# One row-maximum instruction and one exponential for each pair of score tiles, where each tile had its own

## The chip, the cores and the metric

The kernel runs on one core of a Trainium2 chip. The metric is the device time of one execution in microseconds (us), as the median of the runs shown. One further execution was recorded by the hardware profiler, and every row below is from that one.

The engines are PE (matrix multiplication; its weight loads are listed apart as PEld), DVE (vector work), ACT (activation functions), POOL (general work and indirect transfers) and SP (which issues transfers). Each runs its own list of instructions in order, and they wait for each other on semaphores.

## The reference

`x` is 8 batches of 512 tokens of width 128. The result is `x` plus a differential attention of the normalised `x` plus a mixture of experts of the normalised `x`.

```
xn = layernorm(x)
scores = einsum('bqhif,bkhif->ibhqk', q, k) * 8 ** -0.5      # 8 heads, 2 maps, 8 features
atts = softmax(scores); att = atts[0] - diff_weight * atts[1]
o = att @ v; o = o * rsqrt(mean(o * o) + eps) * norm_w
attn = (o @ Wo.T + bo) * (1 - diff_weight)
gates = sigmoid(xn @ Wg); vals, idx = top_k(gates, 2); vals = vals / vals.sum()
ffn = (shared_expert(xn) + sum of the two chosen experts, weighted by vals) / 3
out = x + attn + ffn                                          # expert: silu(x W1) * (x W3) @ W2
```

## The kernel before

**Slots.** The attention has 8 batches x 16 (head, map) pairs x 4 blocks of 128 queries, which is 512 score tiles of 128 x 512. Four tiles make a slot, so there are 128 slots, 16 to a batch. All engines walk the same loop over slots, and inside it over `k = 0..3`, the four tiles. Semaphores are the only order between engines.

**Each score is made twice.** For the softmax's row maximum, `score_max` (L982 to L993) writes a tile with queries on the partitions into a bank of PSUM called S, and DVE's `row_max` (L744 to L751) reduces it to 128 maxima. The maxima are split into two parts by `max_parts`, transposed, and brought by transfers into the operand `qop`. Then `score_exp` (L995 to L1012) writes the same scores with keys on the partitions, less the maximum, into a bank called ST, and ACT's `exp_tile` (L581 to L586) writes the exponential to `probs`. `weigh` (L1014) multiplies the four probability tiles of the slot before with the values, into bank O. `row_max` runs `LEAD = 11` slots ahead of `exp_tile`.

**Banks.** There are two S banks and two ST banks. Tile `n` uses bank `n % 2`. In the first 11 slots, when there is no `score_exp` yet, `score_max` uses all four, and in the last 11 `score_exp` does. PE waits before it writes a bank until the reader of tile `n - 2` is done (L986 to L989, L1002 to L1009). The three banks F serve everything else; a product that takes a bank F waits until its last reader is done (`claim`, L902).

**Order on PE in a slot.** `score_exp` and `score_max` of k = 0 and of k = 1, then `weigh` of the slot before, then what `other` puts in this slot (a transpose, a projection, or the q, k or v of a coming batch), then k = 2 and k = 3, then the experts: `down` of a token tile that was started in the slot before, and `up` of a token tile that starts here. 55 token tiles (16 of the shared expert, 39 of the routed ones) start in slots 10 to 114. In what follows a U slot holds an `up` alone, a D slot a `down`; five slots hold both. Of slots 10 to 115 all but slot 42 hold one or both.

**Order on DVE in a D slot.** `row_max` of k = 0, `gate_u` (L768: the activation's second half, which frees a bank F), `row_max` of k = 1, `gate_hid` (L776: writes `hid`, which `down` waits for), `row_max` of k = 2, then for some slots a small step (`residue_q`, `residue_k` or `add_proj`, which free the bank F that `down` claims next), `row_max` of k = 3.

Of the kernel before, what the change touches and what calls it, by code (L numbers as in the profile page):

```python
# [5 lines left out]
def differential_attention_moe_block(  # L6
# [11 lines left out]
    f32 = mybir.dt.float32  # L18
# [8 lines left out]
    P = 128  # L27
# [37 lines left out]
    FILL0, FILLS, FILL_ROWS = 2, 13, 6  # L65
    RING4 = 4 * (SLOTS - LEAD)
    W = D + 1
# [21 lines left out]
    with ctx:  # L89
# [85 lines left out]

        S = [pb(f"S{i}") for i in range(2)]
        ST = [pb(f"ST{i}") for i in range(2)]
        O = pb("O")
        F = [pb(f"F{i}") for i in range(3)]

        def st_bank(n):
            return ST[n % 2] if n < RING4 or n % 4 < 2 else S[n % 2]

        def s_bank(n):
            return S[n % 2] if n >= 4 * LEAD or n % 4 < 2 else ST[n % 2]

# [158 lines left out]
        def _(gp):  # L345
# [128 lines left out]
            for slot in range(-LEAD, SLOTS + POST):  # L474
                b, s = slot // QUADS, slot % QUADS
                x = norm_at(slot)
                if x is not None:
                    ln_pow(x)
                    normalise(x)
                    add_bias(x)  # L480
                if s == 2 and 1 <= b:
                    unpack(b - 1, 3)
                if s == 3 and 1 <= b:
                    rms_pow(b - 1)
                if s in (6, 10, 14) and 0 <= b < BATCH:
                    unpack(b, (s - 6) // 4)
                for n in range(R_STEPS):
                    if R_POOL.get(n) == slot:
                        route(n)
                if slot >= SCAT0:  # L490
                    for i in range(3):
                        if scat < TOPK * NT:
                            gp.wait_ge(s_mx, 4 * (slot + LEAD) + 1 + i)
                            scatter(scat)
                            scat += 1
                for i in (1, 0):
                    r = routed(tile_at(slot - 3 - i))
                    if r is not None:
                        scatter_y(r, i)

        @block.scalar
        def _(act):
# [77 lines left out]

            def exp_tile(slot, k):  # L581
                n = 4 * slot + k
                act.wait_ge(s_st, n + 1)
                if n >= NP:
                    act.wait_ge(s_av, slot - 1)
                A(probs[:, n % NP, :], st_bank(n)[:, :], ACT.Exp, scale=SCALE).then_inc(s_p, 1)  # L586

# [22 lines left out]
            for slot in range(-LEAD, SLOTS + POST):  # L610
# [7 lines left out]
                for k in range(4):  # L618
                    if 0 <= slot < SLOTS:
                        exp_tile(slot, k)  # L620
                    if k == 1:
# [31 lines left out]
        def _(dve):  # L653
# [89 lines left out]

            def row_max(slot, k):  # L744
                n = 4 * slot + k
                q, hf = slot % QUADS, slot // 8 % 2
                dve.wait_ge(s_s, n + 1)
                if slot % 8 == 0 and k == 0 and slot >= 16:
                    dve.wait_ge(s_ms, 3 * (slot // 8 - 1))
                V.reduce_max(rowmax[hf][:, 1 - k % 2, q // 2 % HC, (2 * q + k // 2) % QT:(2 * q + k // 2) % QT + 1],  # L750
                             s_bank(n)[:, :], AX).then_inc(s_mx, 1)  # L751

            def max_parts(n, i):
                hf = n % 2
                m = rowmax[hf][:, :, :, :].rearrange("p i c t -> p t i c")
                if i == 0:
                    dve.wait_ge(s_mx, 32 * (n + 1))
                    if n >= 2:
# [94 lines left out]
            for slot in range(-LEAD, SLOTS + POST):  # L853
# [8 lines left out]
                for k in range(4):  # L862
                    if slot + LEAD < SLOTS:
                        row_max(slot + LEAD, k)
                    for n in range(R_STEPS):
# [32 lines left out]
        def _(pe):  # L898
# [83 lines left out]
            def score_max(slot, k):  # L982
                n = 4 * slot + k
                b, q, hf = slot // QUADS, slot % QUADS, slot // 8 % 2
                if slot % 8 == 0 and k == 0:
                    pe.wait_ge(s_lay[hf], 16 * 8 * (b + 1))  # L986
                if n >= 4 * LEAD + 2:
                    pe.wait_ge(s_mx, n - 1)
                elif n >= 4:  # L989
                    pe.wait_ge(s_mx, n - 3)  # L990
                c, t, at = q // 2, (2 * q + k // 2) % QT, (1 - k % 2) * BAND
                mm(s_bank(n)[:, :], qop[b % 2][at:at + TERMS, c, t * P:(t + 1) * P], kop[b % 2][at:at + TERMS, c, :],  # L992
                   start=True, stop=True, tile_position=(at, 0)).then_inc(s_s, 1)  # L993

            def score_exp(slot, k):  # L995
                n = 4 * slot + k
                b, q, hf = slot // QUADS, slot % QUADS, slot // 8 % 2
                if slot % 8 == 0 and k == 0:
                    pe.wait_ge(s_ml[hf], 64 * (b + 1))
                    if b == 0:  # L1000
                        pe.wait_ge(s_kone, 64)
                if n >= RING4 + 4:  # L1002
                    pe.wait_ge(s_p, n - 3)
                elif n >= RING4 + 2:
                    pe.wait_ge(s_mx, 4 * SLOTS)
                elif n >= 2:
                    pe.wait_ge(s_p, n - 1)
                else:
                    pe.wait_ge(s_mx, 4 * LEAD - 1 + n)  # L1009
                c, t, at = 2 * (q // 4) + k // 2, q % 4, k % 2 * BAND  # L1010
                mm(st_bank(n)[:, :], kop[b % 2][at:at + BAND, c, t * P:(t + 1) * P], qop[b % 2][at:at + BAND, c, :],  # L1011
                   start=True, stop=True, tile_position=(at, 0)).then_inc(s_st, 1)  # L1012

            def weigh(slot):  # L1014
# [7 lines left out]
                for j in range(4):  # L1022
                    n = 4 * slot + j
                    pe.wait_ge(s_p, n + 1)
                    last = mm(O[VW * j:VW * (j + 1), :], vop[b % 2][:, t, (4 * g + j) // MAPS, :], probs[:, n % NP, :],  # L1025
# [145 lines left out]
```

## Time and profile before

| | |
|---|---|
| median of 3 runs | 678.97 us (677.84 to 679.62) |
| the profiled execution | 684.87 us |
| its span, first to last instruction | 683.0 us |
| PE busy | 626.8 us, 92% |
| DVE busy | 478.1 us, 70% |
| ACT busy | 401.5 us, 59% |
| POOL busy | 243.6 us, 36% |

The busy shares are means over stages that have different limits. The profile models the ends of matrix products, so a busy PE is not PE at its peak. Idle time of an engine counts only where something waits for what that engine does next.

### The profile page before, as it was taken

How to read it: one execution, taken by the hardware profiler on the slowest of the kernel's cores; microseconds unless marked ns; L12 is line 12 of the kernel's file. 1: busy time of each engine (PE TensorE's matmuls, PEld its weight loads, DVE VectorE, ACT ScalarE, POOL GpSimd, SP SyncE). 2: the span in 40 equal slices, each digit the busy share in tenths (PEclk: the TensorE clock that was granted, in tenths of full speed). 3: DMA queues.
4: the chain of work that ended last, by engine and by line, in shares of the span. 5: the costliest groups of instructions: out<-in, count | busy, mean ns of one | idle time of the engine just before them, and what ended most of it. 6: DMA issues, size and time to landing. Idle time of an engine off the chain costs nothing.

```text
span 683.0 us, 11161 instructions
## 1 busy us (share of the span) xinstructions
PE 626.8 (92%) x3570; PEld 329.8 (48%) x3570; DVE 478.1 (70%) x1025; ACT 401.5 (59%) x782; POOL 243.6 (36%) x328
## 2 busy tenths in 40 slices
PE   6698989999999999999999989999999989999894
PEld 5244444545455544555454544555545445455331
DVE  5787666888677877677667666667767666677274
ACT  3004564555666656676667556666666756666772
POOL 7304450057667750133133321333233223323211
PEclk9556798999999999999999999999999999999997
DMA  3817349011313123152423314243242422210292
GB/s 110 210 39 142 39 86 156 11 64 44 97 49 95 56 66 132 39 164 66 125 83 95 121 40 137 81 112 109 68 116 77 140 75 72 82 53 12 67 254 64
DMA packets 54754, 62.26 MB, mean 91 GB/s; under 512 B 7048, under 2 KB 38792, under 8 KB 54696
## 3 DMA queue, kind: packets, MB, share of 16 engines
q1 hardware_dynamic: 49832, 51.68, 28.7%
q0 software_dynamic: 4544, 9.35, 4.3%
q10 hardware_dynamic: 320, 0.52, 0.3%
q8 instruction: 29, 0.48, 0.3%
q14 instruction: 29, 0.24, 0.1%
HBM read 27.50 MB, written 16.59 MB: 65 GB/s over the span
## 4 chain that ended last, share of the span: by engine, by line
PE 71%; DVE 16%; issue 7%; ACT 2%; DMA 1%; POOL 1%; SPq 1%; ACTq 0%; DVEq 0%
PE F L1059 15%; PE O L1025 15%; PE ST L1011 13%; PE F L1071 9%; PE S L992 6%; DVE rowmax L750 6%; DVE hid L781 3%; DVE ub L772 3%; PE F L931 2%; PE F L926 1%; PE F L922 1%; PE F L963 1%; PE ST L992 1%; PE F L1043 1%; PE F L979 1%
## 5 line engine op out<-in xcount | busy, mean ns | idle before, releaser
L750 DVE TENSOR_REDUCE rowmax<-S 128x1 f32<-128x512 f32 x490 | 323.1, 681 | 165.5 <-PE S L992 164.8
L586 ACT ACTIVATE probs<-ST 128x512 f32<-128x512 f32 x490 | 265.8, 595 | 82.5 <-PE ST L1011 79.1
L992 PE MATMUL S<-kop,qop 62*128 62x512 f32 x490 | 197.9, 478 | 8.4 <-DMA kop<-kparts 3.8
L1011 PE MATMUL ST<-qop,kop 64*128 64x512 f32 x490 | 182.9, 453 | 8.5 <-ACT probs L586 5.4
L1025 PE MATMUL O<-probs,vop 128*32 128x512 f32 x1024 | 151.0, 623 | 0.1
L421 POOL DMA_INDIRECT yt<-ysb,xst x78 | 76.6, 982 | 123.7 <-DMA yt<-ysb,xst 109.9
L1011 PEld LDWEIGHTS ST<-qop,kop 64*128 64x128 f32 x490 | 74.6, 188 | 79.8 <-issue 37.9
L992 PEld LDWEIGHTS S<-kop,qop 62*128 62x128 f32 x490 | 81.3, 193 | 26.5 <-DVE rowmax L750 21.1
L380 POOL TENSOR_SCALAR o_inv<-o_inv,ndw 128x8 f32<-128x8 f32 x32 | 10.2, 320 | 201.7 <-DVE o_inv L796 201.5
L1059 PE MATMUL F<-xsT,wrt_all 128*128 128x256 f32 x312 | 76.6, 388 | 2.2 <-ACT xsT L567 1.2
L410 POOL DMA_INDIRECT xs<-xn,slot_i x64 | 62.2, 971 | 25.3 <-DVE rowmax L750 16.3
L1059 PEld LDWEIGHTS F<-xsT,wrt_all 128*128 128x128 f32 x312 | 56.1, 190 | 21.6 <-ACT xsT L567 15.5
L1071 PE MATMUL F<-wrt_all,hid 128*128 128x128 f32 x312 | 44.9, 288 | 12.7 <-DVE hid L781 5.8
L1071 PEld LDWEIGHTS F<-wrt_all,hid 128*128 128x128 f32 x312 | 38.3, 193 | 25.6 <-ACT o_all L554 6.3
L1025 PEld LDWEIGHTS O<-probs,vop 128*32 128x32 f32 x1024 | 23.0, 109 | 50.7 <-issue 38.9
L573 ACT ACTIVATE tb<-F 128x512 f32<-128x512 f32 x55 | 32.8, 597 | 15.3 <-PE F L1059 14.9
L781 DVE TENSOR_TENSOR hid<-F,ub 128x512 f32<-128x512 f32 x55 | 37.4, 679 | 0.0
L772 DVE SCALAR_TENSOR_TENSOR ub<-tb,F 128x512 f32<-128x512 f32 x55 | 37.2, 677 | 0.0
L579 ACT ACTIVATE ysb<-F 128x256 f32<-128x256 f32 x39 | 15.0, 384 | 31.8 <-PE F L1071 31.8
L1059 PE MATMUL F<-xT,wsh 128*128 128x256 f32 x128 | 31.9, 392 | 0.0
L554 ACT ACTIVATE o_all<-F 128x272 f32<-128x272 f32 x32 | 12.7, 398 | 27.9 <-PE F L963 27.9
L963 PEld LDWEIGHTS F<-ident,oT 128*128 128x128 f32 x128 | 13.7, 142 | 28.9 <-issue 28.0
(141 smaller groups left out, 562.8 us busy)
## 6 DMA issues: line engine op xcount, KB each, us to landing
wrt_all<-in_wexp SPq DMA_DIRECT2D x39, 384.0 KB, 3.0
qop<-qparts SPq DMA_DIRECT2D x64, 128.0 KB
kop<-kparts SPq DMA_DIRECT2D x60, 128.0 KB
xs<-xst SPq DMA_DIRECT2D x13, 387.0 KB, 9.7
xst<-xs SPq DMA_DIRECT2D x39, 129.0 KB, 2.8
base<-in_x SPq DMA_DIRECT2D x8, 256.0 KB, 4.0
xn<-yt SPq DMA_DIRECT2D x8, 256.0 KB, 4.6
out_x<-base SPq DMA_DIRECT2D x8, 256.0 KB, 2.6
```

Source lines behind the costliest of these rows:

```text
L410: G.indirect_dma_start(xs[:, :], bass.IndirectOffsetOnAxis(ap=slot_i[:, k, i:i + 1], axis=0), xn[:, i, :], None).then_inc(s_sc, 16)
L421: G.indirect_dma_start(yt[:, :], bass.IndirectOffsetOnAxis(ap=xst[r % NX][:, i, D:W].bitcast(i32), axis=0), ysb[r % 2][:, i, :], None).the ...
L573: A(tb[j % 2][:, :, :].rearrange("p c t -> p (c t)"), F[0][:, :], ACT.Tanh, scale=0.5).then_inc(s_th, 1)
L586: A(probs[:, n % NP, :], st_bank(n)[:, :], ACT.Exp, scale=SCALE).then_inc(s_p, 1)
L750: V.reduce_max(rowmax[hf][:, 1 - k % 2, q // 2 % HC, (2 * q + k // 2) % QT:(2 * q + k // 2) % QT + 1], s_bank(n)[:, :], AX).then_inc(s_mx, 1)
L772: V.scalar_tensor_tensor(out=ub[j % 2][:, :, :].rearrange("p c t -> p (c t)"), in0=tb[j % 2][:, :, :].rearrange("p c t -> p (c t)"), scala ...
L781: V.tensor_tensor(hid[j % 2][:, :, :].rearrange("p c t -> p (c t)"), F[1][:, :], ub[j % 2][:, :, :].rearrange("p c t -> p (c t)"), ALU.mul ...
L992: mm(s_bank(n)[:, :], qop[b % 2][at:at + TERMS, c, t * P:(t + 1) * P], kop[b % 2][at:at + TERMS, c, :], start=True, stop=True, tile_positi ...
L1011: mm(st_bank(n)[:, :], kop[b % 2][at:at + BAND, c, t * P:(t + 1) * P], qop[b % 2][at:at + BAND, c, :], start=True, stop=True, tile_positio ...
L1025: last = mm(O[VW * j:VW * (j + 1), :], vop[b % 2][:, t, (4 * g + j) // MAPS, :], probs[:, n % NP, :], start=(t == 0), stop=(t == QT - 1), ...
L1059: last = mm(bank[:, c * TOK:(c + 1) * TOK], weights(j)[:, at:at + P], tokens(j), start=True, stop=True)
L1071: last = mm(bank[:, i * P:(i + 1) * P], hid[j % 2][:, c, i * P:(i + 1) * P], weights(j)[:, 2 * FF + c * P:2 * FF + (c + 1) * P], start=(c ...
```

## The change

The two S banks become one tensor `SS` of two neighbouring banks, and the two ST banks become `TT`. `row_max` and `exp_pair` (before: `exp_tile`) run for k = 0 and k = 2 only. Each waits until both tiles of its pair are written, and then handles 128 x 1024 elements in one instruction. The semaphores `s_mx` and `s_p` now count pairs. PE writes the same tiles in the same order, but it waits once for a pair, until the reader of the whole pair before is done.

```
-                A(probs[:, n % NP, :], st_bank(n)[:, :], ACT.Exp, scale=SCALE).then_inc(s_p, 1)
+            def exp_pair(slot, i):
+                m = 2 * slot + i
+                act.wait_ge(s_st, 2 * m + 2)
+                if 2 * m >= NP:
                     act.wait_ge(s_av, slot - 1)
+                A(probs[:, 2 * m % NP:2 * m % NP + 2, :], st_pair(m)[:, :, :], ACT.Exp, scale=SCALE).then_inc(s_p, 1)
...
-                dve.wait_ge(s_s, n + 1)
+                dve.wait_ge(s_s, 2 * m + 2)
...
-                V.reduce_max(rowmax[hf][:, 1 - k % 2, q // 2 % HC, (2 * q + k // 2) % QT:(2 * q + k // 2) % QT + 1],
-                             s_bank(n)[:, :], AX).then_inc(s_mx, 1)
+                V.reduce_max(rowmax[hf][:, :, q // 2 % HC, (2 * q + i) % QT], s_pair(m)[:, :, :], AX).then_inc(s_mx, 1)
...
-                    if slot + LEAD < SLOTS:
-                        row_max(slot + LEAD, k)
+                    if slot + LEAD < SLOTS and k % 2 == 0:
+                        row_max(slot + LEAD, k // 2)
...
-                if n >= 4 * LEAD + 2:
-                    pe.wait_ge(s_mx, n - 1)
-                elif n >= 4:
-                    pe.wait_ge(s_mx, n - 3)
+                m = n // 2
+                if k % 2 == 0:
+                    if m > 2 * LEAD:
+                        pe.wait_ge(s_mx, m)
+                    elif m >= 2:
+                        pe.wait_ge(s_mx, m - 1)
...
+                    elif m >= 1:
+                        pe.wait_ge(s_p, m)
```

The change also moves DVE's instructions. Here is DVE's list at slot 55, a D slot in which `residue_q` (the row that reads F and writes qparts) follows `row_max` of k = 2. Before, from the last maxima of slots 53 and 54 on:

```order
L750 TENSOR_REDUCE rowmax<-S 128x1 [waits s_ready] x6
L772 SCALAR_TENSOR_TENSOR ub<-tb,F 128x512 [waits hid_ready,tanh_ready]
L750 TENSOR_REDUCE rowmax<-S 128x1 [waits s_ready]
L781 TENSOR_TENSOR hid<-F,ub 128x512 [waits y_ready,h3_ready,u_ready]
L750 TENSOR_REDUCE rowmax<-S 128x1 [waits s_ready]
L673 TENSOR_TENSOR qparts<-F,qparts 128x512 [waits q_hi]
```

And the same place in the change:

```order
L751 TENSOR_REDUCE rowmax<-SS 128x2 [waits s_ready] x3
L772 SCALAR_TENSOR_TENSOR ub<-tb,F 128x512 [waits hid_ready,tanh_ready]
L781 TENSOR_TENSOR hid<-F,ub 128x512 [waits y_ready,h3_ready,u_ready]
L751 TENSOR_REDUCE rowmax<-SS 128x2 [waits s_ready]
L674 TENSOR_TENSOR qparts<-F,qparts 128x512 [waits q_hi]
```

The work of k = 1 now stands ahead of `gate_u` and no longer between `gate_u` and `gate_hid`, and the work of k = 3 stands ahead of the residue.

On PE the rows stay where they are and the waits move. These are the first rows of slot 55 up to `down` (the rows that read wrt_all and hid) before:

```order
L1011 MATMUL ST<-qop,kop 128x512 [waits probs_ready]
L992 MATMUL S<-kop,qop 128x512 [waits max_done]
L1011 MATMUL ST<-qop,kop 128x512 [waits probs_ready]
L992 MATMUL S<-kop,qop 128x512 [waits max_done]
L1025 MATMUL O<-probs,vop 32x512 [waits probs_ready] x4
L922 MATMUL F<-xT,wqkvT 128x512 [waits xT_copied,m_copied]
```

In the change the same stretch reads:

```order
L1015 MATMUL TT<-qop,kop 128x512 [waits probs_ready]
L994 MATMUL SS<-kop,qop 128x512 [waits max_done]
L1015 MATMUL TT<-qop,kop 128x512
L994 MATMUL SS<-kop,qop 128x512
L1030 MATMUL O<-probs,vop 32x512 [waits probs_ready]
L1030 MATMUL O<-probs,vop 32x512
```

The second tile of a pair has no wait of its own any more; the first one's wait stands for both.

## Rows read from the trace of the kernel before

**Rows 1.** The page: busy time, and the granted TensorE clock in 40 slices, in tenths.
```profile
PE 626.8 (92%) x3570; PEld 329.8 (48%) x3570; DVE 478.1 (70%) x1025; ACT 401.5 (59%) x782; POOL 243.6 (36%) x328
...
PEclk9556798999999999999999999999999999999997
```

**Rows 2.** Groups of instructions by line and shape: busy us, mean ns, idle before, releaser.
```profile
L750 DVE TENSOR_REDUCE rowmax<-S 128x1 f32<-128x512 f32 x490 | 323.1, 681 | 165.5 <-PE S L992 164.8
L586 ACT ACTIVATE probs<-ST 128x512 f32<-128x512 f32 x490 | 265.8, 595 | 82.5 <-PE ST L1011 79.1
...
L788 DVE SCALAR_TENSOR_TENSOR base<-F,base 128x256 f32<-128x256 f32 x16 | 6.8, 422 | 1.8 <-PE F L1071 1.3
```

**Rows 3.** Timeline of PE, slot 75 (D) and the start of 76 (U): start, us, instruction, count.
```profile
432.70 0.73 PE L992 MATMUL S<-kop,qop 62*128 62x512 f32 x2
...
433.37 1.07 PE L1025 MATMUL O<-probs,vop 128*32 128x512 f32 x8
...
435.89 1.13 PE L1071 MATMUL F<-wrt_all,hid 128*128 128x128 f32 x8 [0.19 <-DVE hid L781]
436.95 0.50 PE L1011 MATMUL ST<-qop,kop 64*128 64x512 f32 x1
...
438.99 0.50 PE L1011 MATMUL ST<-qop,kop 64*128 64x512 f32 x1
```

**Rows 4.** Timeline of DVE in slot 75.
```profile
433.27 0.69 DVE L750 TENSOR_REDUCE rowmax<-S 128x1 f32<-128x512 f32 x1 [1.51 <-PE S L992]
433.88 0.68 DVE L772 SCALAR_TENSOR_TENSOR ub<-tb,F 128x512 f32<-128x512 f32 x1
434.47 0.68 DVE L750 TENSOR_REDUCE rowmax<-S 128x1 f32<-128x512 f32 x1
435.07 0.68 DVE L781 TENSOR_TENSOR hid<-F,ub 128x512 f32<-128x512 f32 x1
435.67 1.27 DVE L750 TENSOR_REDUCE rowmax<-S 128x1 f32<-128x512 f32 x2
```

**Rows 5.** Timeline of DVE in slot 6: two steps of the layer norm, the second needs the first.
```profile
88.00 0.36 DVE L662 BATCH_NORM_AGGREGATE mv<-stats 128x2 f32<-128x6 f32 x4
88.40 0.17 DVE L664 TENSOR_SCALAR ve<-mv 128x4 f32<-128x4 f32 x1
```

**Rows 6.** Timeline of PE and of DVE in slot 55, a D slot with residue_q.
```profile
330.05 0.72 PE L992 MATMUL S<-kop,qop 62*128 62x512 f32 x2
...
331.96 1.16 PE L1071 MATMUL F<-wrt_all,hid 128*128 128x128 f32 x8 [1.18 <-DVE qparts L673]
...
330.62 0.69 DVE L750 TENSOR_REDUCE rowmax<-S 128x1 f32<-128x512 f32 x1 [0.23 <-PE S L992]
331.22 0.68 DVE L673 TENSOR_TENSOR qparts<-F,qparts 128x512 fp32r<-128x512 f32 x1
```

**Rows 7.** Timeline of PE in slot 32, a U slot of the shared expert.
```profile
217.69 0.74 PE L992 MATMUL S<-kop,qop 62*128 62x512 f32 x2
...
219.35 0.74 PE L992 MATMUL S<-kop,qop 62*128 62x512 f32 x2
```

**Rows 8.** Timeline of PE from k = 2 of slot 5 to weigh in slot 6; no expert work.
```profile
85.26 0.73 PE L992 MATMUL S<-kop,qop 62*128 62x512 f32 x2
...
86.50 0.50 PE L1011 MATMUL ST<-qop,kop 64*128 64x512 f32 x1 [0.51 <-ACT probs L586]
...
87.79 1.06 PE L1025 MATMUL O<-probs,vop 128*32 128x512 f32 x8
```

**Rows 9.** Timeline of PE, down and what follows in slots 68 and 100, behind add_proj.
```profile
397.34 1.77 PE L1071 MATMUL F<-wrt_all,hid 128*128 128x128 f32 x8 [1.61 <-DVE base L818]
399.04 0.79 PE L1011 MATMUL ST<-qop,kop 64*128 64x512 f32 x1
...
559.11 1.16 PE L1071 MATMUL F<-wrt_all,hid 128*128 128x128 f32 x8 [1.61 <-DVE base L818]
```

**Rows 10.** Windows: us, busy of PE, PEld, DVE, ACT, POOL, granted clock, DMA share, GB/s.
```profile
398.00:400.00 2.00, 2.00 (x10) 1.32 (x8) 0.09 (x1) 0.51 (x2) 0.00 (x0) 0.50 0.00 0
```

More of the change, by code:

```diff
@@ L65, in differential_attention_moe_block @@
     FILL0, FILLS, FILL_ROWS = 2, 13, 6
-    RING4 = 4 * (SLOTS - LEAD)
+    RING2 = 2 * (SLOTS - LEAD)
     W = D + 1
@@ L174, in differential_attention_moe_block, with st_pair, s_pair @@
                 [:, b % 4 * 8:b % 4 * 8 + 8, :].rearrange("p (k t) d -> p k t d", k=TOPK) for b in range(BATCH)]
-        S = [pb(f"S{i}") for i in range(2)]
-        ST = [pb(f"ST{i}") for i in range(2)]
+        SS = ctx.enter_context(nc.psum_tensor("SS", [P, 2, SEQ], f32))
+        TT = ctx.enter_context(nc.psum_tensor("TT", [P, 2, SEQ], f32))
+        S, ST = [[pair[:, i, :] for i in range(2)] for pair in (SS, TT)]
         O = pb("O")
         F = [pb(f"F{i}") for i in range(3)]
[L181 to L185, printed above, removed]
+        def st_pair(m):
+            return TT if m < RING2 or m % 2 == 0 else SS
+        def s_pair(m):
+            return SS if m >= 2 * LEAD or m % 2 == 0 else TT
         s_x = [sem(f"x_loaded{b}") for b in range(BATCH)]
@@ L492, in _ @@
                         if scat < TOPK * NT:
-                            gp.wait_ge(s_mx, 4 * (slot + LEAD) + 1 + i)
+                            gp.wait_ge(s_mx, 2 * (slot + LEAD) + 1 + i // 2)
                             scatter(scat)
@@ L579, in copy_y @@
                 A(ysb[r % 2][:, :, :].rearrange("p s d -> p (s d)"), F[2][:, 0:TOK], ACT.Copy).then_inc(s_yc, 1)
[L581 to L584, printed above, removed]
+            def exp_pair(slot, i):
+                m = 2 * slot + i
+                act.wait_ge(s_st, 2 * m + 2)
+                if 2 * m >= NP:
                     act.wait_ge(s_av, slot - 1)
-                A(probs[:, n % NP, :], st_bank(n)[:, :], ACT.Exp, scale=SCALE).then_inc(s_p, 1)
+                A(probs[:, 2 * m % NP:2 * m % NP + 2, :], st_pair(m)[:, :, :], ACT.Exp, scale=SCALE).then_inc(s_p, 1)
             def gate_exp(b0, b1, bank):
@@ L618, in _ @@
                 for k in range(4):
-                    if 0 <= slot < SLOTS:
-                        exp_tile(slot, k)
+                    if 0 <= slot < SLOTS and k % 2 == 0:
+                        exp_pair(slot, k // 2)
                     if k == 1:
@@ L742, in route, with row_max @@
                     V.tensor_copy(jidx[:, :], jexp[:, :]).then_inc(s_rt, 1)
-            def row_max(slot, k):
-                n = 4 * slot + k
+            def row_max(slot, i):
+                m = 2 * slot + i
                 q, hf = slot % QUADS, slot // 8 % 2
-                dve.wait_ge(s_s, n + 1)
-                if slot % 8 == 0 and k == 0 and slot >= 16:
+                dve.wait_ge(s_s, 2 * m + 2)
+                if slot % 8 == 0 and i == 0 and slot >= 16:
                     dve.wait_ge(s_ms, 3 * (slot // 8 - 1))
-                V.reduce_max(rowmax[hf][:, 1 - k % 2, q // 2 % HC, (2 * q + k // 2) % QT:(2 * q + k // 2) % QT + 1],
-                             s_bank(n)[:, :], AX).then_inc(s_mx, 1)
+                V.reduce_max(rowmax[hf][:, :, q // 2 % HC, (2 * q + i) % QT], s_pair(m)[:, :, :], AX).then_inc(s_mx, 1)
             def max_parts(n, i):
@@ L756, in max_parts @@
                 if i == 0:
-                    dve.wait_ge(s_mx, 32 * (n + 1))
+                    dve.wait_ge(s_mx, 16 * (n + 1))
                     if n >= 2:
@@ L1001, in score_exp @@
                         pe.wait_ge(s_kone, 64)
[L1002 to L1009, printed above, removed]
+                m = n // 2
+                if k % 2 == 0:
+                    if m >= RING2 + 2:
+                        pe.wait_ge(s_p, m - 1)
+                    elif m == RING2 + 1:
+                        pe.wait_ge(s_mx, 2 * SLOTS)
+                    elif m >= 1:
+                        pe.wait_ge(s_p, m)
+                    else:
+                        pe.wait_ge(s_mx, 2 * LEAD)
                 c, t, at = 2 * (q // 4) + k // 2, q % 4, k % 2 * BAND
-                mm(st_bank(n)[:, :], kop[b % 2][at:at + BAND, c, t * P:(t + 1) * P], qop[b % 2][at:at + BAND, c, :],
+                mm(st_pair(m)[:, k % 2, :], kop[b % 2][at:at + BAND, c, t * P:(t + 1) * P], qop[b % 2][at:at + BAND, c, :],
                    start=True, stop=True, tile_position=(at, 0)).then_inc(s_st, 1)
@@ L1023, in weigh @@
                     n = 4 * slot + j
-                    pe.wait_ge(s_p, n + 1)
+                    if j % 2 == 0:
+                        pe.wait_ge(s_p, n // 2 + 1)
                     last = mm(O[VW * j:VW * (j + 1), :], vop[b % 2][:, t, (4 * g + j) // MAPS, :], probs[:, n % NP, :],
```

2 lines of the change are left out of this document (1 added, 1 removed).

## The prediction, made blind

> **What bounds the kernel now.** I read the page first [rows 1]: PE is busy for 92% of the span, DVE for 70%, ACT for 59%, and from the eighth slice on PE's clock is at its full level nearly throughout. So neither engine whose instructions are merged is the bound as a mean. The groups by line say the same: `row_max` stood idle for 165.5 us, 164.8 of them for PE's S tiles [rows 2]. DVE is short of work, not of time.
>
> A share of 92% does not prove that PE sets the pace, so I went to the timeline, slot by slot. U slots are mostly PE's own: products follow each other without a gap. D slots are not. 35 of the 55 D slots last 4.25 to 4.48 us, whether `other` puts a transpose into them or not, and slot 75, one of them, shows why. From its first S at 432.70 to the next slot at 436.95 [rows 3] it is one chain through DVE: `row_max` of k = 0 starts at 433.27, `gate_u` at 433.88, `row_max` of k = 1 at 434.47, `gate_hid` at 435.07, which takes 0.68 [rows 4]; `down` starts 0.14 behind its end, at 435.89, and the next slot 1.06 after that [rows 3]. The sum 0.57 + 0.61 + 0.59 + 0.60 + 0.68 + 0.14 + 1.06 = 4.25 is the whole slot. What the change does to this chain decides.
>
> **The cost of a pair.** No row shows a reduction of 1024 elements. One of 512 takes 0.681 us [rows 2], and two in a row 1.27 [rows 4], which bounds it above if nothing is saved. DVE's 128x256 operation from PSUM takes 0.422 [rows 2] against 0.68 for 128x512 [rows 4], 0.258 for 256 elements; 512 more would cost 0.52, so 1.20 bounds it below. I take 1.22, nearer to the slope, which holds no second start-up, as one instruction holds none. ACT's pair costs 1.19 at most, twice 0.595 [rows 2], and is then still done before the pair's maxima, so DVE's is the wait that ends last.
>
> **D slots.** The pair's `row_max` waits for the second S tile. One tile takes 0.50 and two take 0.73 [rows 3]; a reduction starts 0.07 behind its tile's end (0.57 less 0.50), so the pair's starts at 0.80 and not at 0.57, 0.23 later. `gate_u` comes 1.15 behind it: 1.22 less the 0.07 by which neighbours overlap (0.68 long, 0.61 apart). `gate_hid` needs `gate_u`'s result, and nothing stands between them now. A step of DVE that needs the one ahead starts 0.04 behind its end [rows 5], so `gate_hid` starts 0.72 after `gate_u`. From reduction to `gate_hid` it was 1.80 and becomes 1.87. So `gate_hid` starts at 2.67, 0.30 later than before, and the slot lasts 4.55. The second pair's maxima are done 0.60 + 1.22 + 0.05 behind that start, at 4.54, just in time for the next slot's S.
>
> The price: 27 slots x 0.30 = 8.1. Eight more of the 35 also hold steps of `max_parts`; one of them now fits into the gap that `gate_hid` waits out, so I take 0.2 each, 1.6. Three early D slots, and three that hold an `up` as well, have the same chain: 6 x 0.30 = 1.8. D slots with a transpose of the normalised output, or with v, already last 4.5 to 4.6: nothing.
>
> **D slots with a residue or add_proj.** There `down` waits for a bank F that DVE frees behind `row_max` of k = 2. In slot 55 the S tiles of k = 2 and 3 start at 330.05 and take 0.72, the reduction starts at 330.62, the residue at 331.22, and `down`, which waited 1.18 us for it, at 331.96 [rows 6]. With pairs the reduction starts at 330.05 + 0.72 + 0.07 = 330.84 and the residue at 331.99, 0.77 later. Five slots have a residue and two (68 and 100) `add_proj`: 7 x 0.77 = 5.4.
>
> **U slots.** PE now writes k = 2 only when the pair before is reduced: 0.80 + 1.22 + 0.05 = 2.07 behind the slot's start. A U slot of the shared expert with nothing in `other` comes there after 1.66, 217.69 to 219.35 [rows 7]; it waits 0.41, and six slots are so: 2.5. A U slot of a routed expert transposes its tokens there and comes after 2.04, 436.95 to 438.99 [rows 3]: 13 x 0.03 = 0.4. With anything else in `other` that work and `weigh` hide the wait, and `up` or `down` hide the one ahead of k = 0; without such cover a boundary costs 0.4 or more.
>
> **Slots without expert work.** At ten boundaries of slots 0 to 9 and behind slot 42, k = 3 is followed at once by k = 0. It went from k = 2 of slot 5 at 85.26 to k = 0 of slot 6 at 86.50, held by the exponentials, and to `weigh` at 87.79: 2.53 [rows 8]. With pairs the S of k = 0 waits until 2.07, and `weigh` comes 0.67 later (432.70 to 433.37 [rows 3]), at 2.74: 11 x 0.2 = 2.2. In the last slots `weigh` waits for a whole pair where it had taken its first tile earlier; I put 0.07 on ten slots, 0.7. The first eleven slots, where two pairs of banks alternate, I leave at nothing: DVE saves about 0.05 on each of 22 pairs, and `residue_q`, which PE's next product waits for, comes 0.6 later there.
>
> **The clock.** In slots 68 and 100 `down` waited 1.61 us alike [rows 9]. Behind the first of these waits the granted clock was 0.50 [rows 10], the lower level of 1.2 GHz; `down` took 1.77 in place of 1.16, and the next ST product 0.79 [rows 9] in place of 0.50. Behind the second nothing fell. The drop cost 0.6 in `down` and about as much in the products behind it, 1.3. The seven waits of the residue slots become 1.95 to 2.4 us. I take three further drops, 3.9; none to ten, 0 to 13, are the bounds.
>
> **Sum.** 8.1 + 1.6 + 1.8 + 5.4 + 2.5 + 0.4 + 2.2 + 0.7 + 3.9 = 26.6 us on the profiled execution's 684.87 makes 711.5. That execution was 0.9% over the median; scaled by 678.97 / 684.87 the forecast is 705 us.
>
> What a merged instruction saves is real but lies elsewhere: 256 pairs at 1.22 in place of 1.27 are 13 us of DVE's time. DVE idles for longer than that behind S alone, so it goes into idle time.
>
> **Rivals.**
>
> *Fewer instructions win.* If instructions' start-up is what D slots wait for, 13 us come off: 666 us. For it speaks that a D slot's chain does run through DVE. Against it: only 1.80 us of the chain hold reductions and gates, and with a pair it is 1.87, after a later start. It decides once a pair takes under 0.92 us, which makes up for 0.23 + 0.07; the bound below is 1.20. The Trainium skill ("VectorE: DVE Perf Modes", Rules for kernel authors) advises for chained DVE operations to lower their count. By that rule this rival would be the forecast; slot 75's rows speak against it, because the operations that are merged don't follow each other there.
>
> *The waits are covered.* If `weigh` and the expert products hide the coarser waits in D slots too, what stays is 2.5 + 2.2 less some small saving: 679 to 683 us. For it: most U slots are covered so. Against it: nothing stands in front of `down`, and PE waited for `hid` there already [rows 3].
>
> *PE loses its clock.* The added waits come in every second slot. With twenty drops of 1.3 the sum is 22.7 + 26 = 48.7, or 727 us. For it: slot 68. Against it: the waits of slots 55 and 100, 1.18 and 1.61, cost no clock, and an ordinary D slot's wait becomes only 0.3 longer.
>
> **How the numbers follow.** My forecast has a chance of 0.78, the lost clock 0.12, the covered waits 0.05 (0.03 of it within 0.3%) and the win by fewer instructions 0.05. The range: at the low end D slots pay 0.2, the residues 0.5 and the clock nothing, about 14 us in all, 693; at the high end a pair takes 1.27 (0.05 twice in some 50 slots, 5 us) and the clock drops ten times (9 more than counted), 719. A part of the lost clock lies above, so I take 691 to 724. A difference of 0.3%, 2 us, is about what can be told from none. Slower 0.92, same 0.03, faster 0.05.
>
> **What would show it.** Right: slot 75 lasts about 4.55; its `row_max` starts 0.80 behind the slot's start and `gate_hid` directly behind `gate_u`; a pair takes 1.22 and the exponential 1.0 to 1.2; slot 55's `down` waits about 1.95 for the residue; `row_max` idles longer behind S although it is busy some 13 us less. Wrong: a pair under 1 us; D slots of 4.25; or a clock line with many low slices, which would put the loss on PE's clock and not on DVE's chain.

## The result, and the profile after

| | before | the change |
|---|---|---|
| median of 10 runs, us | 680.48 (677.73 to 684.81) | 716.75 (711.89 to 721.05) |
| the profiled execution, us | 684.87 | 718.01 |
| its span, us | 683.0 | 716.2 |

The change is slower: the ratio is 1.0522, with an interval of 1.0482 to 1.0563. The forecast was 705 us, in a range of 691 to 724. By the profiled executions, on which its sum was made, it expected 26.6 us more, and 33.1 came. The ratios, here and below, are not quotients of the medians shown, and one execution of the kernel with pairs of exponentials alone (690.02 us) counts as slow and is left out of its ratio.

The page of the changed kernel, to be held against [rows 1] and [rows 2]: busy times, the granted clock in slices, and the groups of the two merged instructions.

```profile
PE 621.5 (87%) x3570; PEld 321.9 (45%) x3570; DVE 468.6 (65%) x769; ACT 392.2 (55%) x526; POOL 243.6 (34%) x328
...
PEclk9555599999999999999999989999999999999997
...
L751 DVE TENSOR_REDUCE rowmax<-SS 128x2 f32<-128x1024 f32 x245 | 299.7, 1223 | 202.6 <-PE SS L994 202.2
L587 ACT ACTIVATE probs<-TT 128x1024 f32<-128x1024 f32 x245 | 250.6, 1023 | 153.5 <-PE TT L1015 151.1
```

DVE and ACT each have 256 instructions fewer and some 9 us less work, and the kernel takes 33 us more. `row_max` now stands idle for 202.2 us behind PE's SS tiles, where it was 164.8: the time saved turned into waiting, and more. The clock line has a second difference: the four slices behind its first read 5555, where they read 5567.

Where the 33 us lie was read slot by slot. A slot's length is the distance from its first exponential to that of the next slot, in the change less before:

| place | more, us | forecast |
|---|---|---|
| up to slot 0 | 0.6 | 0 |
| slots 0 to 9 | 8.8 | 2.0 |
| D slots without a small step that frees F | 12.3 | 11.5 |
| the seven slots with a residue or `add_proj`, with what follows them | 13.2 | 5.4 and the clock's 3.9 |
| slots 16, 28, 32, 34 (U, shared expert, nothing else) | 1.6 | 2.5 |
| slots 67 and 99 | -2.4 | 0 |
| slot 10; slots 42 and 43; the last slots | -1.2; 0.5; -0.3 | 0; 0.2; 0.7 |
| sum | 33.1 | 26.6 with 0.4 for routed U slots |

**An ordinary D slot.** Slot 75 again, first PE, then DVE, in the changed kernel's timeline (start, us, instruction, count, and the wait ahead of it). These answer to [rows 3] and [rows 4].

```profile
456.99 0.73 PE L994 MATMUL SS<-kop,qop 62*128 62x512 f32 x2
...
459.08 0.51 PE L994 MATMUL SS<-kop,qop 62*128 62x512 f32 x2
...
460.49 1.13 PE L1076 MATMUL F<-wrt_all,hid 128*128 128x128 f32 x8 [0.68 <-DVE hid L781]
461.55 0.49 PE L1015 MATMUL TT<-qop,kop 64*128 64x512 f32 x1
```

```profile
457.80 1.23 DVE L751 TENSOR_REDUCE rowmax<-SS 128x2 f32<-128x1024 f32 x1 [1.59 <-PE SS L994]
458.94 0.68 DVE L772 SCALAR_TENSOR_TENSOR ub<-tb,F 128x512 f32<-128x512 f32 x1
459.65 0.69 DVE L781 TENSOR_TENSOR hid<-F,ub 128x512 f32<-128x512 f32 x1
460.26 1.22 DVE L751 TENSOR_REDUCE rowmax<-SS 128x2 f32<-128x1024 f32 x1
```

From the slot's first SS at 456.99 the maxima start 0.81 later (forecast 0.80), `gate_u` 1.14 behind them (1.15), `gate_hid` 0.71 behind that (0.72), `down` 0.84 behind that, and the next slot 1.06 after `down`: 4.56, where the forecast was 4.55. PE's wait in front of `down` grew from 0.19 to 0.68. The growth in the wait is more than the 0.30 of the slot, because PE reaches `down` 0.18 earlier, 2.82 behind the slot's first SS and not 3.00.

**A D slot with a residue.** Slot 55, as [rows 6]: PE, then DVE; behind them a window from just after `down` starts, with the columns of [rows 10].

```profile
347.45 0.73 PE L994 MATMUL SS<-kop,qop 62*128 62x512 f32 x2
...
350.13 2.08 PE L1076 MATMUL F<-wrt_all,hid 128*128 128x128 f32 x8 [1.95 <-DVE qparts L674]
352.14 0.79 PE L1015 MATMUL TT<-qop,kop 64*128 64x512 f32 x1
```

```profile
348.26 1.23 DVE L751 TENSOR_REDUCE rowmax<-SS 128x2 f32<-128x1024 f32 x1 [0.18 <-PE SS L994]
349.40 0.68 DVE L674 TENSOR_TENSOR qparts<-F,qparts 128x512 fp32r<-128x512 f32 x1
```

```profile
350.50:353.00 2.50, 2.50 (x12) 1.91 (x11) 0.00 (x0) 0.38 (x1) 0.10 (x1) 0.50 0.00 0
```

The residue starts 1.95 behind the slot's SS of k = 2, before 1.17; the difference is 0.78, and the forecast was 0.77. But `down` itself now takes 2.08 where it took 1.16, because the granted clock behind the wait is 0.50, PE's lower level of 1.2 GHz. Slot 55 went from 5.72 to 7.89.

**The early slots.** The first SS of three pairs one after another, in the changed kernel's timeline of PE, slots 0 and 1, and DVE's reduction of the first pair:

```profile
55.62 1.22 PE L994 MATMUL SS<-kop,qop 62*128 62x512 f32 x2
...
58.19 0.98 PE L994 MATMUL SS<-kop,qop 62*128 62x512 f32 x2
...
60.76 0.98 PE L994 MATMUL SS<-kop,qop 62*128 62x512 f32 x2
...
56.91 1.23 DVE L751 TENSOR_REDUCE rowmax<-SS 128x2 f32<-128x1024 f32 x1 [0.32 <-PE SS L994]
```

A pair takes 2.57 here, not the 2.07 of the forecast, since PE's own part of the round runs at the lower clock: two SS tiles take 0.98 to 1.22 and not 0.73. DVE starts 1.29 behind the first of them, takes 1.23, and PE goes on 0.05 later. The granted clock stays at its lower level from 18.97 to 87.23 us without a break; before it did so from 18.8 to 63.2 and again from 70 to 80. Two short drops follow in either kernel, the last in slot 10 or just ahead of it.

### The profile page after: what moved, and what is told of

Same layout as the page of the kernel before. It is cut to its first block, busy times and chain, and to the rows that moved or that the text cites. A ratio compares the mean times of both kernels' runs of the same rounds, so it can differ in the third digit from the quotient of the medians.

```text
span 716.2 us, 10397 instructions
## 1 busy us (share of the span) xinstructions
PE 621.5 (87%) x3570; PEld 321.9 (45%) x3570; DVE 468.6 (65%) x769; ACT 392.2 (55%) x526; POOL 243.6 (34%) x328
## 2 busy tenths in 40 slices
DMA packets 54748, 62.22 MB, mean 87 GB/s; under 512 B 7048, under 2 KB 38792, under 8 KB 54696
## 4 chain that ended last, share of the span: by engine, by line
PE 66%; DVE 15%; issue 11%; ACT 5%; DMA 1%; SPq 1%; POOL 0%; DVEq 0%; ACTq 0%
PE F L1064 14%; PE TT L1015 13%; PE O L1030 12%; PE F L1076 9%; PE SS L994 6%; DVE hid L781 4%; DVE ub L772 3%; DVE rowmax L751 3%; ACT probs L587 3%; PE F L922 2%; PE F L926 1%; PE F L931 1%; PE F L1048 1%; PE F L979 1%; PE F L963 1%
## 5 line engine op out<-in xcount | busy, mean ns | idle before, releaser
L751 DVE TENSOR_REDUCE rowmax<-SS 128x2 f32<-128x1024 f32 x245 | 299.7, 1223 | 202.6 <-PE SS L994 202.2
L587 ACT ACTIVATE probs<-TT 128x1024 f32<-128x1024 f32 x245 | 250.6, 1023 | 153.5 <-PE TT L1015 151.1
L1015 PE MATMUL TT<-qop,kop 64*128 64x512 f32 x490 | 190.4, 459 | 20.2 <-ACT probs L587 14.6
L994 PE MATMUL SS<-kop,qop 62*128 62x512 f32 x490 | 176.6, 475 | 6.8 <-DMA kop<-kparts 3.5
L1015 PEld LDWEIGHTS TT<-qop,kop 64*128 64x128 f32 x490 | 78.5, 192 | 92.5 <-ACT probs L587 43.7
L994 PEld LDWEIGHTS SS<-kop,qop 62*128 62x128 f32 x490 | 69.3, 196 | 12.0 <-DVE rowmax L751 5.8
L1076 PE MATMUL F<-wrt_all,hid 128*128 128x128 f32 x312 | 47.4, 299 | 28.1 <-DVE hid L781 17.4
L1076 PEld LDWEIGHTS F<-wrt_all,hid 128*128 128x128 f32 x312 | 40.4, 203 | 44.2 <-issue 14.1
L1076 PE MATMUL F<-wsh,hid 128*128 128x128 f32 x128 | 19.0, 294 | 13.9 <-DVE hid L781 10.0
L361 POOL TENSOR_TENSOR rstd<-ve,half 128x4 f32<-128x4 f32 x8 | 8.2, 1021 | 58.0 <-DVE ve L665 58.0
```

The source lines that it names most:

```text
L587: A(probs[:, 2 * m % NP:2 * m % NP + 2, :], st_pair(m)[:, :, :], ACT.Exp, scale=SCALE).then_inc(s_p, 1)
L751: V.reduce_max(rowmax[hf][:, :, q // 2 % HC, (2 * q + i) % QT], s_pair(m)[:, :, :], AX).then_inc(s_mx, 1)
L994: mm(s_pair(m)[:, 1 - k % 2, :], qop[b % 2][at:at + TERMS, c, t * P:(t + 1) * P], kop[b % 2][at:at + TERMS, c, :], start=True, stop=True, ...
L1015: mm(st_pair(m)[:, k % 2, :], kop[b % 2][at:at + BAND, c, t * P:(t + 1) * P], qop[b % 2][at:at + BAND, c, :], start=True, stop=True, tile_ ...
L1076: last = mm(bank[:, i * P:(i + 1) * P], hid[j % 2][:, c, i * P:(i + 1) * P], weights(j)[:, 2 * FF + c * P:2 * FF + (c + 1) * P], start=(c ...
```

## The experiments

My theory is that the loss comes from the **maxima**: the merged reduction starts later and gives both banks back at once, so DVE's gates, the residues and PE's next pair come later, and PE's clock follows. The rivals: the exponentials, made coarse in the same way, have a share; or the order in which DVE's list now stands (the whole pair ahead of the gates and of the residue) costs all of it, and the merged instruction nothing. All ratios are to the kernel before, run beside on the same chip; kernels of different batches are compared by these.

| kernel | median us (range, runs) | ratio (95% interval) | slots 0 to 9 | slot 32 | slot 55 | slot 75 |
|---|---|---|---|---|---|---|
| before, profiled execution | | | 53.72 | 4.26 | 5.72 | 4.26 |
| the change | 716.75 (711.89 to 721.05, 10) | 1.0522 (1.0482 to 1.0563) | 62.54 | 4.67 | 7.89 | 4.56 |
| pairs of exponentials alone | 686.18 (678.56 to 690.02, 8) | 1.0016 (0.9973 to 1.0060) | 58.12 | 4.44 | 5.72 | 4.26 |
| pairs of maxima alone | 720.23 (716.38 to 721.14, 4) | 1.0551 (1.0514 to 1.0588) | 59.92 | 4.69 | 7.48 | 4.56 |
| change, residues early | 695.60 (692.03 to 697.40, 4) | 1.0183 (1.0132 to 1.0234) | 59.33 | 4.69 | 5.35 | 4.56 |
| change, filler products | 707.34 (705.32 to 710.15, 4) | 1.0371 (1.0331 to 1.0412) | 52.46 | 4.67 | 7.89 | 4.56 |
| before, gate first | 667.96 (666.13 to 669.03, 4) | 0.9793 (0.9735 to 0.9852) | 53.76 | 4.26 | 5.72 | 3.66 |
| change, gate first | 696.15 (693.50 to 699.62, 4) | 1.0198 (1.0134 to 1.0262) | 62.22 | 4.69 | 6.49 | 4.18 |
| before, gate first, residues early | 657.29 (656.38 to 659.41, 4) | 0.9636 (0.9581 to 0.9692) | 51.15 | 4.26 | 5.28 | 3.66 |
| change, gate first, residues early | 677.45 (675.12 to 683.01, 10) | 0.9967 (0.9924 to 1.0009) | 62.40 | 4.67 | 5.33 | 4.16 |
| the same order, pairs of exponentials alone | 663.39 (660.89 to 665.88, 4) | 0.9710 (0.9665 to 0.9755) | 56.32 | 4.44 | 5.29 | 3.69 |
| the same order, pairs of maxima alone | 684.20 (677.47 to 686.05, 10) | 1.0015 (0.9980 to 1.0050) | 61.41 | 5.00 | 5.28 | 3.84 |
| before, gate first, residues early, squares late | 652.81 (651.74 to 653.67, 4) | 0.9563 (0.9536 to 0.9590) | 51.11 | 4.26 | 5.29 | 3.66 |
| the same with filler products | 649.81 (649.11 to 650.70, 4) | 0.9526 (0.9499 to 0.9552) | 48.89 | 4.26 | 5.30 | 3.66 |

### Each half of the change alone

The exponentials stay merged and the maxima go back to one tile each:

```
-                V.reduce_max(rowmax[hf][:, :, q // 2 % HC, (2 * q + i) % QT], s_pair(m)[:, :, :], AX).then_inc(s_mx, 1)
+                V.reduce_max(rowmax[hf][:, 1 - k % 2, q // 2 % HC, (2 * q + k // 2) % QT:(2 * q + k // 2) % QT + 1],
+                             s_pair(n // 2)[:, 1 - k % 2, :], AX).then_inc(s_mx, 1)
...
-                    if slot + LEAD < SLOTS and k % 2 == 0:
-                        row_max(slot + LEAD, k // 2)
+                    if slot + LEAD < SLOTS:
+                        row_max(slot + LEAD, k)
```

PE's waits on `s_mx` are those of before. The other half alone does the opposite: `exp_tile` for each k, with PE's old waits on `s_p`:

```
-            A(probs[:, 2 * m % NP:2 * m % NP + 2, :], st_pair(m)[:, :, :], ACT.Exp, scale=SCALE).then_inc(s_p, 1)
+            A(probs[:, n % NP, :], st_pair(n // 2)[:, k % 2, :], ACT.Exp, scale=SCALE).then_inc(s_p, 1)
```

> One exponential for a pair, but a row maximum for each tile as before. Theory 1 (the loss is in DVE's chain: the pair's maxima start with the second tile, and steps behind them come later): D slots stay at 4.25 us, slot 55 at 5.72, and the time is 680 to 687, the rest being slots 0 to 9, where the next k = 0 waits for the exponentials. Rival (PE's coarser wait for the exponentials, ST's ring, is half of the loss): D slots above 4.4 and 695 to 705.

> One row maximum for a pair, but an exponential for each tile as before. Theory 1: D slots 4.55, slot 55 at 6.5 or more, the time 705 to 718, nearly all of the change. Rival (ST's ring): 690 to 702. If the two halves need each other, both this and the run with exponentials alone lie near 680.

The exponentials alone give 1.0016, the maxima alone 1.0551, the change 1.0522. So the maxima hold the loss. The interval of the first includes 1, no change, and that of the second includes the ratio of the whole change; its median, 720.23, lies 2 us above what I had expected. The D slots show it best: slot 75 stays at 4.26 with the exponentials merged and goes to 4.56 with the maxima merged.

Slots 0 to 9 are another matter, as both halves count there: the exponentials alone add 4.4 us, the maxima alone 6.2, both together 8.8. With the exponentials alone the rest of the kernel gives more than half of that back, in part by chance: in slot 68 (6.20 against 7.10) `down` waited 1.62, as it had before, and this time the clock did not drop.

### DVE's order: the residues early

`residue_q`, `residue_k` and `add_proj` go from behind the maxima of k = 2 to behind `gate_hid`, in the changed kernel:

```
                     if k == 1 and x is not None:
                         ln_bias(x)
+                    if k == 1:
+                        if s == 7 and 1 <= b + 2 < BATCH:
+                            residue_q(b + 2)
...
                     if k == 2:
-                        if s == 7 and 1 <= b + 2 < BATCH:
-                            residue_q(b + 2)
```

> The changed kernel with residue_q, residue_k and add_proj ahead of the maxima of k = 2 and 3, not behind. Theory 1: slot 55 falls from 7.89 to about 5.2 (residue as soon as its copy is there, down behind it), the clock does not drop behind those waits, and the time falls by some 10 us to 704 to 710. Rival (the clock's drops come from PE's idle share everywhere, not from these waits): the seven slots gain 0.8 each, the low stretches stay, 711 to 714.

The ratio fell from 1.0522 to 1.0183 (21 us by the medians, 23.6 by the profiled executions), twice the 10 that I had expected. Slot 55 in its timeline, DVE and then PE:

```profile
338.17 0.69 DVE L781 TENSOR_TENSOR hid<-F,ub 128x512 f32<-128x512 f32 x1
338.98 0.69 DVE L674 TENSOR_TENSOR qparts<-F,qparts 128x512 fp32r<-128x512 f32 x1
339.58 1.22 DVE L751 TENSOR_REDUCE rowmax<-SS 128x2 f32<-128x1024 f32 x1
```

```profile
338.24 0.72 PE L995 MATMUL SS<-kop,qop 62*128 62x512 f32 x2
...
339.72 1.16 PE L1077 MATMUL F<-wrt_all,hid 128*128 128x128 f32 x8 [0.76 <-DVE qparts L674]
340.81 0.50 PE L1016 MATMUL TT<-qop,kop 64*128 64x512 f32 x1
```

The residue now stands ahead of the second pair's maxima, `down` waits 0.76 and not 1.95, and takes 1.16 again. All stretches of lower clock behind slot 10 are gone, but for the one in the last 12 us, which every version here has. The seven places together went from 13.2 over before to 5.1 under it, 18.3; slots 0 to 9 gave 3 more, and 2.5 lie ahead of slot 0. The order in these places, and the clock drops that follow from it, is thus the largest single item, and it had cost 5 us in the kernel before too.

### PE's clock in the early slots

Ten small products whose results nobody uses are put on PE behind k = 3 of slots -4 to 9, where nothing else would run:

```
+                        if -4 <= slot <= 9:
+                            fill(10)
                         j = tile_at(slot - 1)
...
+            def fill(n):
+                pe.wait_ge(*free[1])
+                for _ in range(n):
+                    mm(F[1][:, 0:P], ident_b[:, :], ident_b[:, :], start=True, stop=True)
```

> The changed kernel with ten small products into an idle bank F at the end of each slot from -4 to 9, to keep PE's clock up; their results are not used. If the loss of 9 us in slots 0 to 9 is the lower clock, the clock is at its full level from before slot 1 on and the time falls to 708 to 712. If it is the wait of k = 0 for the pair itself, slots 0 to 9 stay as long as they are and the time is 715 to 722.

The windows of the same stretch, 65 to 75 us, in the change and then in the change with fillers, columns as in [rows 10]:

```profile
65.00:75.00 10.00, 8.26 (x32) 4.18 (x32) 3.00 (x3) 3.95 (x6) 1.45 (x2) 0.50 0.96 115
```

```profile
65.00:75.00 10.00, 9.10 (x76) 5.27 (x72) 6.20 (x14) 5.41 (x8) 2.95 (x5) 1.00 0.90 110
```

With more work on PE the granted clock is 1.00 there in place of 0.50 (2.4 and not 1.2 GHz), and slots 0 to 9 take 52.46 us, less than the 53.72 of before. Slot 10 starts at 109.11, where it started at 119.41 in the change and at 109.97 before. So what the early slots lost goes for the most part by way of PE's clock. As I read it, the coarser waits thin PE's work out, the clock stays low, and PE's part of each round is longer. Not all of it does. Fillers take 2.2 us off these slots with single tiles too (51.11 to 48.89, last two rows of the table), and with fillers in both, pairs still take 3.6 more (52.46 against 48.89, with DVE's list in a different order).

### The gate first, with and without pairs

`gate_u` goes to the head of DVE's slot, ahead of the maxima, in the kernel before and in the change:

```
+                if tile_at(slot - 1) is not None:
+                    gate_u(tile_at(slot - 1))
                 for k in range(4):
...
-                    if j is not None and k == 0:
-                        gate_u(j)
```

> The kernel before with gate_u ahead of row_max of k = 0 in D slots, no pairs. Theory 1: gate_hid starts at about 1.2 and not at 2.4 behind the slot's start, D slots fall from 4.25 to about 3.95 (then S of k = 3 waits for the maximum of k = 1), and the time is 668 to 675. Rival (D slots are PE's own): no difference, 679 to 684.

> The changed kernel with gate_u ahead of the pair's maxima in D slots; nothing else moves. gate_u needs only the tanh, which is done before the slot starts, so gate_hid can follow the pair's maxima at 0.80 + 1.15 = 1.95 behind the start. Theory 1 (DVE's chain to hid bounds D slots): they fall from 4.56 to about 4.15, where the second pair's maxima hold the next slot's S, and the time falls by some 17 us to 697 to 703. Rival (the wait for the pair's release of S bounds them just as much): D slots stay above 4.4 and the time above 708.

And the same with the residues early as well, in both:

> As the run before it, and residue_q, residue_k and add_proj stand ahead of row_max of k = 2. Theory 1: slot 55 falls from 5.72 to about 5.3 and no clock drops behind slot 68: 4 us less than the run with gate_u alone, 663 to 671. Rival: the residue waits for its copy and holds the maxima up, so nothing is gained, 668 to 675.

> The changed kernel with both moves. Theory 1: the two gains add, 717 less 21 less 17, 676 to 684; the pairs then cost 8 us or more against the single tiles in the same order (the run before this one), from the U slots without cover, slots 0 to 9, and D slots 0.2 longer. Rival (the pairs only lost by the order of DVE's list): equal to the single tiles within 3 us.

Slot 75 in the changed kernel with the gate first, DVE and then PE:

```profile
444.10 0.69 DVE L772 SCALAR_TENSOR_TENSOR ub<-tb,F 128x512 f32<-128x512 f32 x1 [0.64 <-ACT tb L574]
445.04 1.23 DVE L751 TENSOR_REDUCE rowmax<-SS 128x2 f32<-128x1024 f32 x1 [0.25 <-PE SS L994]
446.18 0.68 DVE L781 TENSOR_TENSOR hid<-F,ub 128x512 f32<-128x512 f32 x1
447.13 1.23 DVE L751 TENSOR_REDUCE rowmax<-SS 128x2 f32<-128x1024 f32 x1 [0.26 <-PE SS L994]
```

```profile
444.23 0.73 PE L994 MATMUL SS<-kop,qop 62*128 62x512 f32 x2
...
446.32 0.51 PE L994 MATMUL SS<-kop,qop 62*128 62x512 f32 x2
...
447.01 1.14 PE L1076 MATMUL F<-wrt_all,hid 128*128 128x128 f32 x8
...
448.41 0.50 PE L994 MATMUL SS<-kop,qop 62*128 62x512 f32 x2
```

And in the kernel of before with the gate first and the residues early:

```profile
416.09 0.69 DVE L772 SCALAR_TENSOR_TENSOR ub<-tb,F 128x512 f32<-128x512 f32 x1 [0.81 <-ACT tb L573]
416.78 1.29 DVE L750 TENSOR_REDUCE rowmax<-S 128x1 f32<-128x512 f32 x2
417.99 0.68 DVE L781 TENSOR_TENSOR hid<-F,ub 128x512 f32<-128x512 f32 x1
```

```profile
416.22 0.73 PE L993 MATMUL S<-kop,qop 62*128 62x512 f32 x2
...
418.81 1.13 PE L1072 MATMUL F<-wrt_all,hid 128*128 128x128 f32 x8 [0.19 <-DVE hid L781]
419.87 0.50 PE L1012 MATMUL ST<-qop,kop 64*128 64x512 f32 x1
```

Two things are to be seen. The first is what the order is worth. `gate_u` could start before the slot's maxima, as its tanh ends just ahead of the slot's first S (`gate_u` starts at 416.09, behind its wait for `tb`, and S at 416.22). Moved there, it takes 0.60 off slot 75 in the kernel of before (4.26 to 3.66). The estimate had been 3.95, with `gate_hid` at 1.2 behind the slot's S and a wait of PE for the maximum of k = 1. `gate_hid` comes at 1.77, where it was 2.37; `down` follows 0.82 later and the next slot 1.06 after that, so the wait for the maximum does not set the slot's length. The residues' early place takes another 11 us off by the medians, where 4 had been expected: in the traces 6.3 in the seven slots and those behind them, and 2.6 in slots 0 to 9.

The second is what limits pairs once the order is good. In the change with the gate first, `down` no longer waits at all. PE's SS tiles start at 444.23, 446.32 and 448.41, 2.09 apart each time, and DVE waits 0.25 for PE in each half: two SS tiles, the reduction that needs both, two more SS tiles. Two banks that are read as one are a single buffer, and PE and DVE take turns at it. With single tiles the two banks alternate and the slot takes 3.66, with pairs 4.18 (4.15 had been expected).

In the same order, pairs cost 677.45 against 657.29, 20 us. I had expected 8 or more. Of the 22.7 us between the profiled executions 11.3 lie in slots 0 to 9 (62.40 against 51.15), 14.9 in the D slots, 0.2 to 0.6 in most of them, and 1.6 in four U slots that nothing covers; slots 67 and 99 give 2.4 back and slot 10 gives 1.4. The order is therefore not the whole of the cost, and the merge by itself is a loss of 3%.

### Which half costs that in the good order

> Exponentials in pairs, maxima single, with gate_u and the residues moved ahead. Theory 1 (the maxima's pairs are what costs): D slots as with single tiles, 3.66 and 4.01, the time 657 to 664 against 657 with single exponentials. Rival (in the faster order the wait for a pair of exponentials counts as well): D slots over 3.8 and 665 or more.

> Maxima in pairs, exponentials single, in the same order as the run before. Theory 1: D slots 4.17 and 4.33 as in the changed kernel in this order, the time 672 to 680. Rival: half of the 20 us between pairs and single tiles, 664 to 669.

These are the two halves of the first experiments with both moves made. The exponentials' pairs cost 6 us over single tiles (663.39 against 657.29), 5 of them in slots 0 to 9. The maxima's pairs alone cost as much as both merges together: their profiled execution spans 679.5 us, that of both 680.3. The table's slots 32 and 75 seem to differ between these two (5.00 and 3.84 against 4.67 and 4.16), but there the mark has moved and not the work: a single exponential of k = 0 starts ahead of PE's wait for the maxima, a pair's exponential behind it. By PE's first SS, slot 75 with the maxima's pairs alone lasts 4.16:

```profile
432.38 0.49 PE L995 MATMUL SS<-kop,qop 62*128 62x512 f32 x1
...
436.54 0.50 PE L995 MATMUL SS<-kop,qop 62*128 62x512 f32 x2
```

With both merges it lasts 4.17 (433.24 to 437.41), and slots 75 and 76 together last 8.88 in either kernel. So once the maxima are in pairs, pairs of exponentials add nothing in these slots.

The medians are not equal: 684.20, where I had expected 672 to 680, against 677.45. The ranges overlap. The granted clock of a whole execution was 0.933 in four of the ten here, and 0.953 or 0.954 in five of the ten with both merges. Why it was, is open.

### The best version

`squares` stood between the maxima of k = 2 and k = 3, and the next slot's first S waited for the latter in slots 67 and 99. In the change the merged reduction had moved ahead of it, as its timeline of DVE at slot 66 shows:

```profile
406.26 1.22 DVE L751 TENSOR_REDUCE rowmax<-SS 128x2 f32<-128x1024 f32 x1
407.39 0.28 DVE L805 CUSTOM_DVE_ANT_0 sq<-o_n 128x128 f32<-128x128 f32 x1
```

The steps of `squares` take 1.5 us together, and the next slot no longer waits for what stands behind them. This was the change's clearest gain, 1.21 us in each of slots 67 and 99. To have this without pairs, `squares` moves behind k = 3, on top of the two other moves; a second kernel adds the fillers:

```
-                        if s == 2 and b >= 1:
-                            squares(b - 1)
...
                     if k == 3:
+                        if s == 2 and b >= 1:
+                            squares(b - 1)
```

> Single tiles with gate_u and the residues ahead, and squares behind row_max of k = 3, where the change had put it. If squares between the maxima of k = 2 and k = 3 held up the next slot's S (the changed kernel gained 1.2 us in each of slots 67 and 99), these two and slot 35 fall by 1.2 and the time by 3 to 4 us, 652 to 656. Rival: those slots wait for something else and the time stays at 657.

> As the run before it, with the ten small products at the end of slots -4 to 9. If the clock in slots 0 to 9 costs here as it did with pairs, where the filling gave 10 us, the clock is at its full level from about 60 us on and the time falls by 5 to 10 us, to 643 to 650. Rival: the kernel with single tiles keeps its clock anyway, no difference.

The first reaches 652.81 us, with slot 67 at 5.27 where it was 6.48; the second 649.81, a ratio of 0.9526. The first is also the fairer measure of the merge, as its list of DVE has `squares` where the change has it: against its 0.9563, the change with both moves stands at 0.9967, a loss of 4% and not of 3%. The fillers gained 3 us here and not 5 to 10: with single tiles the early slots had been at 51.11 and not at 62.5. The last version beats both kernels. Its page:

```profile
PE 610.7 (94%) x3710; PEld 328.5 (51%) x3710; DVE 485.7 (75%) x1025; ACT 400.9 (62%) x782; POOL 243.8 (38%) x328
...
PEclk9557999999999999999999999999999999999997
```

It has more instructions than any other kernel here, all 1025 of DVE and 140 further products, and is the fastest.

## Why the prediction held, step by step

The direction, the mechanism and the range held, and the median lies 1.7% above the forecast. That the range held owes something to luck: its upper end had room for ten drops of the clock, and what filled the room was for the most part slots 0 to 9. By the prediction's own steps:

- **The cost of a pair.** Forecast 1.22 for the reduction and 1.0 to 1.2 for the exponential; measured 1.223 and 1.023. The bounds from neighbouring rows were enough.
- **D slots.** Forecast 11.5 with the `max_parts` and early ones, measured 12.3. The step "with v: nothing" was 0.26 short in slots 58 and 90, and the three slots that also hold an `up` lost 0.45 to 0.55 and not 0.30; the early ones lost 0.16 to 0.19. That the maxima are the cause was shown by the two halves.
- **Residue or add_proj, and the clock.** The move of 0.77 was right, but this and "The clock" were too small together: 9.3 forecast, 13.2 measured. Five drops of the clock behind waits of PE lie in these slots, where it had been one (and one in slot 10). Slot 39, without a drop, rose to 6.48, slots 23 and 55, with one, to 7.89, so a drop costs 1.41 and not 1.3. Moving the residues made the waits shorter (0.76 in slot 55) and the drops went with them.
- **Slots without expert work.** This is the step that was most mis-sized: 2.0 forecast for slots 0 to 9, 8.8 measured. The 2.53 of slot 5 [rows 8], at the full clock, was taken for all ten boundaries. But the slots ahead of it run at 1.2 GHz, where a pair takes 2.57, and in the change that level lasts until 87.2 us. The fillers showed it. The clock rival had this mechanism, yet counted only drops behind single waits.
- **U slots.** Forecast 2.5 for six slots of the shared expert, 1.6 measured: the wait of 0.41 came in four of them (slot 32: 4.67), while slots 12 and 18 did not change. These two were at 4.91 and 4.65 before the change already, because steps of the experts' routing stand between their maxima on DVE and PE waited for S there too: in the timeline of before, slot 12's maximum of k = 1 runs from 123.71 to 124.39 and S of k = 3 starts at 124.44. Routed U slots stayed as they were.
- **Not foreseen:** the 2.4 us that slots 67 and 99 gained by the changed order of `squares`, which the order of instructions would have shown.

**The rivals.** "Fewer instructions win" had DVE 13 us less busy and the kernel at 666. DVE was 9.5 us less busy and the kernel went up. The Trainium skill ("VectorE: DVE Perf Modes", Rules for kernel authors) advises a lower count of operations for chained DVE operations. The runs here do not bear it out: two reductions and two exponentials fewer in each slot cost 5%. That a gate stood between the reductions is only a part of the reason. With the gate first they follow each other (the row x2 at 416.78), and merging them still took slot 75 from 3.66 to 4.18, as the pair waits for its second tile and gives both banks back at once. "The waits are covered" fell with slot 75. "PE loses its clock" was true in part: four more drops, where the sum had three and this rival twenty, and the early slots.

What stays open: why a wait of PE lowers the clock in one slot and not in another that waits as long, and why the kernel with the maxima's pairs alone, in the good order, so often ran at a lower granted clock than that with both halves. Four banks for the maxima, so that two pairs alternate, were not tried; the eight banks of this kernel are all in use.

## What to carry to other kernels

Two buffers that one instruction reads together are one buffer: before merging, lay the round (fill both, read both, fill again) beside what it has to hide under; here it was 2.09 us, twice a slot, against a slot of 3.66 that single tiles allow. Ask what stands behind a merged instruction on its in-order engine and who waits for that; moving the steps that others wait for ahead of the reductions gained 3.6% (0.9636), while the merge took 9.5 us, 1.4% of the span, off DVE's busy time and gained nothing by it. And price a wait at the clock of the stretch in which it lies, not at that of a convenient slot elsewhere.

## What the runs showed of the hardware

- A reduction over two neighbouring banks of PSUM in one instruction takes 1223 ns where one bank takes 681; an exponential takes 1023 where it took 595. By these durations a pair saves 139 and 167 ns. But neighbours overlap, as two reductions in a row take 1.27 us [rows 4], and DVE's busy time fell by 9.5 us for 256 pairs, 37 ns each, where the prediction had 13 us.
- A wait of PE of 1.95 us was followed by a drop of the granted clock to 0.50 in slot 55, and one of nearly the same length was not in slot 39, shown here by its `down` in the changed kernel's timeline, which still takes 1.16:

```profile
269.43 1.16 PE L1076 MATMUL F<-wsh,hid 128*128 128x128 f32 x8 [1.94 <-DVE qparts L674]
```

- Products that do nothing made a kernel faster: ten small ones in each of 14 slots took the change from 1.0522 to 1.0371. PE's granted clock was at its full level from 64.4 us on and not from 87.2, and 10.1 of the 12.7 us between the profiled executions lie in slots 0 to 9.
- Between before and the change PE's busy time went from 626.8 to 621.5 us while the kernel took 33 us longer. A busy sum does not show a changed clock or a changed order; the slots do.
